# Weights and inputs in one run per partition, and column sums at four column positions

**Trace summary.** The page is one execution under the profiler, slowest core; times in us unless marked ns, Lnnn a source line. Parts: engine busy times, 40 slices in busy tenths (PEclk is TensorE's granted clock), DMA queues, the critical chain, the costliest instruction groups (busy, mean ns, idle before and its releaser), DMA issues.

```text
span 1795.1 us, 15312 instructions; the slowest of 8 cores (1762.9 to 1795.1 us)
## 1 busy us (share of the span) xinstructions
PE 1363.4 (76%) x5908; PEld 563.1 (31%) x5908; DVE 343.6 (19%) x598; ACT 278.8 (16%) x588; POOL 58.5 (3%) x83
## 2 busy tenths in 40 slices
PE   0155556059958666979999997899999979999950
PEld 0125522013323222323444432244444323444420
DVE  3321000050000000533100023520000543100034
ACT  1032246000000000630000027000000730000000
POOL 3000000000000000000000000000000000000000
PEclk9995569579978888978999999799999988999985
DMA  5000029922999997263724507074252344533205
GB/s 100 0 12 6 1 14 128 189 104 34 196 194 179 198 202 169 34 201 109 266 94 187 141 1 224 35 258 158 123 161 74 65 170 152 223 129 153 94 0 187
DMA packets 72925, 222.81 MB, mean 124 GB/s; under 512 B 10821, under 2 KB 60085, under 8 KB 68470
## 3 DMA queue, kind: packets, MB, share of 16 engines
q0 software_dynamic: 58544, 154.10, 35.9%
q1 hardware_dynamic: 14310, 67.73, 11.2%
HBM read 205.32 MB, written 67.43 MB: 152 GB/s over the span
## 4 chain that ended last, share of the span: by engine, by line
PE 58%; another core or an unknown queue 14%; DMA 11%; DVE 7%; ACT 4%; issue 3%; POOL 1%; SPq 0%; DVEq 0%; ACTq 0%; POOLq 0%
PE ps L844 40%; DMA wtb<-WT 4%; DMA uTb<-uT 4%; PE ps L815 3%; PE ps L819 2%; PE ps L847 2%; PE ps L850 1%; DMA o<-outf 1%; DVE bnbuf L654 1%; PE ps L767 1%; PE ps L423 1%; PE ps L768 1%; DMA scr<-col 1%; PE ps L788 1%
## 5 line engine op out<-in xcount | busy, mean ns | idle before, releaser
L844 PE MATMUL ps<-wtb,r1b 128*128 128x512 bf16 x3968 | 895.8, 385 | 74.2 <-DVE wtb L647 74.2
L844 PEld LDWEIGHTS ps<-wtb,r1b 128*128 128x128 bf16 x3968 | 382.3, 99 | 580.1 <-issue 151.3
L756 ACT CAST scr<-ps 128x512 bf16<-128x512 f32 x64 | 36.8, 589 | 989.8 <-PE ps L850 831.7
L709 DVE CAST scr<-ps 128x512 bf16<-128x512 f32 x64 | 43.1, 690 | 585.9 <-PE ps L850 585.4
L654 DVE BATCH_NORM_STATS2 bnbuf<-scr 128x6 f32<-128x512 bf16 x128 | 88.9, 694 | 13.4 <-DVE scr L709 0.7
L647 DVE TENSOR_TENSOR wtb<-wtb,eyeb 128x128 bf16<-128x128 bf16 x32 | 5.1, 221 | 376.0 <-DMA wtb<-WT 376.0
L665 DVE TENSOR_SCALAR outf<-scr,bnagg,sigcol 128x1024 f32<-128x1024 bf16 x64 | 51.6, 812 | 122.1 <-DMA o<-outf 121.3
L803 PE MATMUL ps<-m_row,onesr 1*128 1x512 f32 x8 | 8.2, 1121 | 76.4 <-ACT statrow L740 76.4
L815 PE MATMUL ps<-r1b,catb 128*36 128x512 bf16 x128 | 53.9, 421 | 15.9 <-DVE r1b L693 15.9
L767 PE MATMUL ps<-r1b,onescb 128*1 128x512 bf16 x128 | 49.2, 384 | 12.8 <-ACT uTb L734 12.2
L819 PE MATMUL ps<-wtb,r1b 128*128 128x512 bf16 x128 | 53.4, 417 | 0.0
(11 more groups left out here) (683 smaller groups left out, 787.0 us busy)
## 6 DMA issues: line engine op xcount, KB each, us to landing
wtb<-wscr POOLq DMA_DIRECT2D x24, 4096.0 KB, 14.0
wtb<-WT POOLq DMA_DIRECT2D x8, 4096.0 KB, 54.4
wscr<-wtb SPq DMA_DIRECT2D x8, 4096.0 KB, 20.4
o<-outf SPq DMA_DIRECT2D x64, 512.0 KB, 3.8
uTb<-uT POOLq DMA_DIRECT2D x16, 1024.0 KB, 13.7
g<-cvb_re POOLq DMA_DIRECT2D x1, 1024.0 KB, 7.3
g<-cvb_im POOLq DMA_DIRECT2D x1, 1024.0 KB, 10.2
catb<-CatA POOLq DMA_DIRECT2D x1, 288.0 KB, 8.5
```

Source lines behind the costliest of these rows:

```text
L709: V.tensor_copy(scr_of(tb, os), ps[(os * 4 + tb) % 8][0:128, 0:512]).then_inc(v_ev, 1)
L844: T.matmul(ps[bi][0:128, 0:512], r1b[:, it * TT + tb * 128:it * TT + (tb + 1) * 128], wtb[par][:, it * 512:(it + 1) * 512], start=(it == 0 ...
```

**Starting point.**

| What | us |
|---|---|
| Median of three runs (lowest to highest) | 1793.85 (1790.65 to 1803.67) |
| Profiled execution, span of its slowest core | 1795.1 |
| Spans of the eight cores in it | 1762.9 to 1795.1 |
| TensorE / VectorE / ScalarE busy | 1363.4 / 343.6 / 278.8 |
| VectorE waiting for the eight WT loads, in all | 376.0 |
| WT load, issue to landing, median (8 loads, 4,096 KB written each) | 54.4 |
| wscr load, the same (24 loads) | 14.0 |
| u load, the same (16 loads, 1,024 KB written each) | 13.7 |
| A one-row VectorE operation of the statistics, 1x512 | 0.68 |

**Task.**

```python
x = L0_attn_u                                  # (2, 8192, 4096) float32
K = _s4_kernel(Lambda, p, q, B, Ct, step, 4096)
y = causal_convolution(x, K) + D[0] * x        # along the last axis, 4096 long
x = layernorm(x + y)                           # over the same axis
base  = x @ W.T + b                            # W is 4096 x 4096
gates = softmax(x @ Wr.T)                      # 4 experts
lora  = sum_e gates[e] * 2.0 * ((x @ A[e].T) @ Bm[e].T)   # rank 8
out = layernorm(x + base + lora)
```

**Change tried.** The host lays out WT and uT so that each transfer reads one run per partition: 64 KB for a weight slice and 16 KB for a quarter of u, instead of 2 KB runs. The two column sums go to partitions 0 and 32 of one bank and 64 and 96 of the other, four sums in place of two, with as many matmuls as before; two more VectorE operations add the halves.

```diff
@@ -37,8 +37,8 @@
     def dti(name, shp, dtype=F32, kind="ExternalInput"):
         return nc.dram_tensor(name, shp, dtype, kind=kind)
 
-    uT = dti("uT", [D4, ntok])
-    WT = dti("WT", [D4, D4])
+    uT = dti("uT", [4 * ntile, 128, 8 * TT])
+    WT = dti("WT", [8, 128, NCH * 512])
     CatA = dti("CatA", [D4, 36])
     BmTd = dti("BmTd", [32, D4])
     biasd = dti("biasd", [D4])
@@ -120,8 +120,7 @@
         def u_dma(t, q):
             h = q % 2
             return G.dma_start(out=uTb[:, 8 * h * TT:(8 * h + 8) * TT],
-                               in_=AP(uT.ap().tensor, 8 * q * 128 * ntok + t * TT,
-                                      [[ntok, 128], [128 * ntok, 8], [1, TT]])).then_inc(d_u[h], 16)
+                               in_=uT.ap()[4 * t + q, :, :]).then_inc(d_u[h], 16)
 
         N_IN = 20 * 16
         mark = {}
@@ -678,8 +677,10 @@
                 V.memset(carry[0][:, :], 0.0).then_inc(v_zc, 1)
                 V.wait_ge(pe_st, 16 * (t + 1))
                 vch(V.tensor_scalar_mul(m_row[0:1, :], ps[6][0:1, 0:512], 1.0 / D4))
+                vch(V.scalar_tensor_tensor(m_row[0:1, :], ps[6][32:33, 0:512], 1.0 / D4, m_row[0:1, :], OP.mult, OP.add))
                 vch(V.tensor_mul(lnt2, m_row[0:1, :], m_row[0:1, :]))
-                V.scalar_tensor_tensor(lnt2, ps[7][0:1, 0:512], 1.0 / D4, lnt2, OP.mult, OP.subtract).then_inc(v_mv, 1)
+                vch(V.scalar_tensor_tensor(lnt2, ps[7][64:65, 0:512], 1.0 / D4, lnt2, OP.mult, OP.subtract))
+                V.scalar_tensor_tensor(lnt2, ps[7][96:97, 0:512], 1.0 / D4, lnt2, OP.mult, OP.add).then_inc(v_mv, 1)
                 V.wait_ge(v_mv, t + 1)
                 V.tensor_scalar_add(lnt2, lnt2, EPS).then_inc(v_var, 1)
                 V.wait_ge(a_B, 2 * (t + 1))
@@ -762,10 +763,11 @@
                 if c == 0 and t > 0:
                     wait_bank_free(T, t - 1, 7, 2)
                     wait_bank_free(T, t - 1, 7, 3)
-                for k in range(2):
-                    f, l = c == 0 and k == 0, c == 15 and k == 1
-                    T.matmul(ps[6][0:1, 0:512], onescb[:, :], r1b[:, sl(c, k, 32)], start=f, stop=l)
-                    m = T.matmul(ps[7][0:1, 0:512], onescb[:, :], uTb[:, sl(c, k)], start=f, stop=l)
+                f, l = c == 0, c == 15
+                T.matmul(ps[6][0:1, 0:512], onescb[:, :], r1b[:, sl(c, 0, 32)], start=f, stop=l)
+                T.matmul(ps[6][32:33, 0:512], onescb[:, :], r1b[:, sl(c, 1, 32)], start=f, stop=l)
+                T.matmul(ps[7][64:65, 0:512], onescb[:, :], uTb[:, sl(c, 0)], start=f, stop=l)
+                m = T.matmul(ps[7][96:97, 0:512], onescb[:, :], uTb[:, sl(c, 1)], start=f, stop=l)
                 m.then_inc(pe_st, 1)
 
             T.wait_ge(v_setup, 1)
@@ -869,7 +871,7 @@
                 if t == 0:
                     if os >= 2:
                         G.wait_ge(d_wx[par], 16 * (os // 2))
-                    src = AP(WT.ap().tensor, os * 512, [[D4, 128], [128 * D4, NCH], [1, 512]])
+                    src = WT.ap()[os, :, :]
                 else:
                     G.wait_ge(d_wx[par], 64)
                     src = wscr.ap()[os, :]
@@ -917,7 +919,8 @@
     ntok = ntile * TT
     f32 = np.float32
     u = np.ascontiguousarray(inputs["L0_attn_u"], dtype=f32).reshape(-1, D4)
-    WTh = np.ascontiguousarray(np.asarray(inputs["L0_ffn_W"], dtype=f32).T)
+    WTh = np.asarray(inputs["L0_ffn_W"], dtype=f32).T.reshape(NCH, 128, 8, 512)
+    WTh = np.ascontiguousarray(WTh.transpose(2, 1, 0, 3)).reshape(8, 128, NCH * 512)
     CatAh = np.ascontiguousarray(np.concatenate([
         np.asarray(inputs["L0_ffn_A"], dtype=f32).transpose(2, 0, 1).reshape(D4, 32),
         np.asarray(inputs["L0_ffn_Wr"], dtype=f32).T], axis=1))
@@ -973,7 +976,8 @@
     in_maps = []
     for c in range(NCORES):
         m = dict(common)
-        m["uT"] = np.ascontiguousarray(u[c * ntok:(c + 1) * ntok].T)
+        uc = u[c * ntok:(c + 1) * ntok].reshape(ntile, TT, 4, 8, 128)
+        m["uT"] = np.ascontiguousarray(uc.transpose(0, 2, 4, 3, 1)).reshape(4 * ntile, 128, 8 * TT)
         in_maps.append(m)
     return in_maps
```

**Outcome.** Change in run time: -2.5%.

The changed kernel takes 1750.18 us (median; 1794.83 us for the kernel before on the same chip). The ratio is 0.975, with a 95% interval of 0.972 to 0.979: about 45 us less. The profiled execution has a span of 1748.9 us on its slowest core, core 7; the eight cores lie between 1729.0 and 1748.9 us.

A forecast was written before the change was run, and what follows sets the result against it. Transfers were taken to bound the first tile's weight slices, about 46 us each. Gains of 60, 20 and 12 us less 6 us of VectorE cost gave 86 us less, 1708 us; predicted 1710 us, range 1680 to 1780.

The forecast's parts named there:

- the statistics: Column sums at four positions: nothing gained on TensorE, as ScalarE sets the stage; two more VectorE operations per tile cost 6 us.
- The period: First tile, five slices behind the first two: time per slice falls from 46 to about 34 us, 60 us less.
- the fill: First two weight slices, 45 and 38 us before TensorE starts its products: about 20 us less.
- The byte rate: Transfers: near 36 ns fixed per packet plus near 25 GB/s per engine; a slice then needs 21 to 25 us, not 28.5.
- Input loads: Loads of u, about 10 us on the chain, lose about 2 us each, two per tile: some 12 us less.
- The rival: Cast or shared memory sets 294 GB/s: loads stay, VectorE's 6 us are added, 1800 us; no chance of its own given.

**Why the prediction was right in direction and twice too large.**

**Main cause.** The kernel became faster by 2.5% (ratio 0.975, interval 0.972 to 0.979) because the float32 weight slices of the first tile load faster, and the transfer engines set that stretch before and after. With the weights' layout changed alone the kernel took 0.983 of the time before (0.975 to 0.991); with the four column positions alone 0.9998 (0.997 to 1.003). In means of eight cores 35.7 of the 41.4 us gained come before the last weight slice has landed; against an execution with the old loads and the four positions alone it is 25.6 of 29.4.

**Right in what, and by what luck.** The forecast added up 86 us less and 45 came; the direction followed from the part of the kernel that it named, the loads of the weights. The 1750.2 us lie inside the stated 1680 to 1780 us because that range reached far to the slow side, not because the terms were right: the largest was over three times too large, and two smaller ones erred the other way (the statistics were forecast to cost 6 us and cost nothing, and the gain up to the third slice was not counted).

In what follows, packet time is what the packets of a transfer took, spread over the 16 transfer engines, and a transfer in company is one beside which other loads or stores run.

**Two causes in it, not one.** The forecast named one: 4096 packets of 2 KB per slice, each with a fixed cost. Three variants of the whole change, with other layouts of the weights, say otherwise. With 2 KB packets kept, but the rows of W lengthened from 16 to 18 KB, the kernel took 0.984 of the time before (0.981 to 0.988); with 2 KB runs 64 bytes apart 0.985 (0.981 to 0.990); with four 16 KB runs per partition, 16 MB apart, 0.977 (0.973 to 0.981); with the whole change on the same chip 0.9785 (0.972 to 0.985). Long runs are thus worth about 0.7 points (some 12 us): every execution with 16 KB runs was shorter than every one with lengthened rows, 1742.9 to 1750.5 us against 1753.3 to 1764.5. The other 1.5 points are shared by the end of the even spacing (a 2 KB piece at every 16 KB) and the input's new layout, which all of these kernels have; the kernel's time does not part them. The three periods between the third slice and the sixth do, since hardly any input is loaded in them: the input loads are asked for at most 12 us before they end. In means of eight cores a slice took 43.1 us there before (42.4 with the four positions alone), 40.8 to 41.1 with 2 KB packets at another spacing, and 39.1 to 40.2 with long runs; its packets took 31.5, then 29.9 to 30.3, then 26.0 to 26.7 us. So spacing and length both count in company.

Where a slice loads by itself the length alone shows: on the slowest cores 28.6 us of packet time with 2 KB packets in rows of 16 and of 18 KB, 24.5 to 25.1 with long runs. How the memory suffers from the spacing, no run here shows.

The Trainium skill, "DMA: Bandwidth & Descriptors", section "Latency and other measured facts", reports slow copies where partitions lie a large power of two apart, a cure by some KiB of padding, and channel aliasing as an unverified inference. The cure agrees with the lengthened rows here, though the distances that the page lists begin at 512 KiB and the partitions of W lay 16 KB apart. The far runs, with partitions 128 KB apart and 16 MB between runs, were not slowed.

**The period, the term that failed.** The forecast let each of the five slices behind the fill go from 46 to 34 us: 60 us. Measured: 44.5 to 41.1, so 17 us. It added times that load and store need alone (21 to 25 and 10 to 11 us) and set the sum against a period measured in company. Like with like, the lone times of before, 28.5 and 10.5, already add up to 39 and not to 46. In company (means of eight cores) a slice's packets took 31.6 us before and 27.4 after, those of its store 12.5 and 11.0. After, that adds up to 38.4 in place of 34, and the input loads for the next tile, in the last two of the five periods, bring it to 40.5 of the 41.1. The five-slice stretch of the slowest core, share in the last column, before and after:

```profile
q0 software_dynamic: 22442, 22.87, 75.2%
q1 hardware_dynamic: 720, 20.97, 27.9%
```

```profile
q0 software_dynamic: 932, 22.58, 71.2%
q1 hardware_dynamic: 720, 20.97, 27.6%
```

Of 231.5 and 205.4 us these are 174 and 146 us for loads, 65 and 57 for stores: nothing is left over for another limit.

**The byte rate.** The forecast fitted 36 ns per packet and 25 GB/s per engine, and so about 400 GB/s for long runs. (The fit was loose: it gives 118 ns for a packet of 2 KB, where 111 were measured.) A lone slice with one run per partition moved 342 GB/s on the slowest core and 359 in the mean of eight, 306 in company. With only the upper half of each float32 word stored, so half the bytes read and nothing cast, it was 390 GB/s alone and 340 in company, and the kernel took 1664.4 us. So the time of a load falls by more than half with half the bytes read and no cast; what part the cast has was not tried by itself. The 400 GB/s came from loads of stored bfloat16 weights in later tiles, also without a cast, and did not carry over to the float32 slices. The Trainium skill, "HBM Reference", section "Specifications (TRN2)", gives about 358 GB/s per core while both cores of a pair read; an estimate from that figure is 23.4 us for a slice of 8.39 MB. The 24.5 us of the slowest core and the mean of 23.4 agree; the 390 and 400 GB/s without a cast lie above the figure, so it alone does not settle what holds the float32 loads. That neighbours' traffic is the reason was not tried, since no run left a core alone.

**The fill**, the loads of the first two slices, was forecast at 20 us less. The second slice landed 13.9 us earlier (345.9 instead of 359.8, means of eight cores), but 3.1 of these come before the load starts: the first slice was asked for at 279.1 us before and at 276.0 after, and at 276.3 and 276.4 in the kernels with the four positions alone and with the weights' layout alone, whose input is laid out as before. The loads themselves gave 10.8 us, from 80.7 to 69.9. 4.8 more came up to the third slice, which the forecast did not count.

**Input loads** were forecast at 12 us less, two per later tile. On the chain such a load took 9.8 us where it took 10.3. From a later tile's first matmul to VectorE's first read of the sums it was 50.9 us with the four positions alone and 49.4 with the whole change (means of eight cores and three tiles), so the new input layout is worth about 1.4 us per tile there, 4 us in three. The input's layout alone was not run.

**Statistics.** The forecast put 6 us more on VectorE and nothing on TensorE. The first was right: from VectorE's first read of the sums to the broadcast it was 4.35 us and is 5.95, 1.6 us more per tile. Before (core 3) and after (core 7):

```profile
784.26 0.68 DVE L680 TENSOR_SCALAR m_row<-ps 1x512 f32<-1x512 f32 x1 [2.89 <-PE ps L768]
788.61 2.04 PE L803 MATMUL ps<-m_row,onesr 1*128 1x512 f32 x2 [4.46 <-ACT statrow L740]
...
1074.72 0.68 DVE L679 TENSOR_SCALAR m_row<-ps 1x512 f32<-1x512 f32 x1 [1.91 <-PE ps L770]
1080.67 2.04 PE L805 MATMUL ps<-m_row,onesr 1*128 1x512 f32 x2 [6.07 <-ACT statrow L741]
```

The second was not. A chunk of the convolution in the middle of a tile got no shorter, as forecast: 2.81 to 2.88 us before, 2.88 by ScalarE after, though its four sums now take 0.47 us instead of 0.98. But the stage from a later tile's first matmul to the first read of the sums took 50.9 us with the four positions alone and 52.9 with the old sums on the same chip. Of these 2.0 us, 0.7 lie behind the last chunk, where no other work covers the sums: the read follows their start after 0.6 us instead of 1.3. Another 1.1 lie in the chunk with the longest wait for input, 4.5 us instead of 5.6. So the term put at nothing was worth about 2 us per tile and cancelled VectorE's 1.6: with the four positions alone the kernel took 0.9998 of the time before.

**The rival**, that the cast or the shared memory sets the rate and nothing is gained, was wrong as stated: the time fell. Half of it may hold: long runs do stop at a rate below the one hoped for, and without the cast, at half the bytes, the rate was higher.

**What to carry to other kernels.**

Price a transfer in the company in which it runs: set a sum of lone times against a sum of lone times, never against a measured period. When strided loads are slow, longer rows are worth a try before a new layout; here 2 KB more per 16 KB row, with the input's new layout in the same kernel, brought 0.984 of the time, and runs of 16 or 64 KB 0.975 to 0.979. A term that looks hidden behind another engine still shows at the end of a stage and at its waits: four sums at a time gave 2 us per tile where nothing was forecast. Where transfers set a stretch, halving the bytes read, without a cast, moved the limit to TensorE and was worth 1664 against 1746 us; the shape of the packets was worth less.

**What was not expected of the hardware.**

Matmuls that write one row each at four column positions start and end within 0.01 us of each other. TensorE, one chunk of the kernel after (start us, us):

```profile
1038.05 0.38 PE L767 MATMUL ps<-r1b,onescb 128*1 128x512 bf16 x1 [0.52 <-ACT uTb L735]
1038.05 0.38 PE L768 MATMUL ps<-r1b,onescb 128*1 128x512 bf16 x1
1038.05 0.38 PE L769 MATMUL ps<-uTb,onescb 128*1 128x512 bf16 x1
1038.06 0.38 PE L770 MATMUL ps<-uTb,onescb 128*1 128x512 bf16 x1
1038.52 0.38 PE L790 MATMUL ps<-carry,pstat 128*128 128x512 bf16 x1
```

Packets of two queues overlap on one engine when they are short: over the five slices the shares of the load and store queues add up to 1.08 with 2 KB packets in lengthened rows, to 1.00 with 16 KB runs and to 0.99 with runs of 64 KB (means of eight cores). Long runs also hold the store back. In the mean of eight cores it landed 20 us after its request beside loads in 2 KB packets, 25 beside 16 KB runs and 35 beside 64 KB runs. Yet the slices came 41.1 us apart with the last and 40.8 with the second, against 44.5 before.

And a wait for weights costs more than its length, since the granted clock falls with it: it was 0.83 over the five slices before, 0.89 after, and 1.00 in the kernel without a cast, where TensorE worked 157.5 of 159 us. After a wait of 15.7 us the first block of 32 matmuls took 9.06 us instead of 7.01. Chain of waits of the kernel after, and the granted clock (PEclk) in the first 4 us of that block and in the rest:

```profile
658.97 9.06 PE ps L846 x32
668.56 7.01 PE ps L846 x32
```

```profile
core 7: us, PE busy (x) PEld busy (x) DVE busy (x) ACT busy (x) POOL busy (x), PEclk, DMA share, GB/s
658.97:663.00 4.03, 4.03 (x10) 1.42 (x11) 0.94 (x2) 0.00 (x0) 0.00 (x0) 0.50 1.02 325
663.00:668.00 5.00, 5.00 (x24) 2.08 (x23) 0.00 (x0) 0.00 (x0) 0.00 (x0) 1.00 1.02 400
```

So the block began at 0.50 (1.2 GHz) and ended at 1.00 (2.4 GHz).
